# When eight memory pieces are asked for around four row gathers, in a three-stage attention kernel

### Which function is being tuned?

```python
qp = jnp.einsum('bld,ed->ble', q, Wq)
scores = jnp.einsum('bld,bmd->blm', qp, kv)       # kv: ctx_1024, (8, 1024, 256)
idx = jnp.argmax(scores, axis=-1)
mem = jnp.take_along_axis(kv, idx[..., None], axis=1)
mkv = jnp.einsum('bld,ed->ble', mem, Wkv)
mk, mv = jnp.split(mkv, 2, axis=-1)
...
x = x + _L0_xattn_ref(_layernorm(x, axis=-1), ctx_1024, ...)
x = x + _L0_attn_ref(_layernorm(x, axis=-1), ...)
x = x + _L0_ffn_ref(_layernorm(x, axis=-1), ...)
```

### What does the change do?

The sixth and seventh piece (b = 5 and 6) are asked for without waiting; the eighth (b = 7) waits for gather 0 to be issued instead of gather 1. No computation, size or buffer differs.

```diff
             for b in range(B):
 
-                if b == 5:
+                if b == 7:
                     sp.wait_ge(rows_asked, 1)
-                if b == 7:
-                    sp.wait_ge(rows_asked, 2)
                 sp.dma_start(ctxT[:, b], A["ctxT"][b]).then_inc(ld_ctx[b], 16)
```

### Where does the old version spend its time?

One profiled execution on the slowest core, in us unless ns is written; L12 is line 12 of the kernel. 1 busy time (PEld: TensorE's weight loads), 2 busy tenths in 40 slices (PEclk: granted clock), 3 DMA queues, 4 the chain that ended last, 5 costly groups with the idle time before them and its releaser, 6 DMA issues.

```text
span 319.0 us, 6104 instructions
## 1 busy us (share of the span) xinstructions
PE 279.5 (88%) x2448; PEld 211.4 (66%) x2448; DVE 195.8 (61%) x380; ACT 115.7 (36%) x227; POOL 109.0 (34%) x104
## 2 busy tenths in 40 slices
PE   6967966899999996979639999999999999999772
PEld 2523344587588485768527778788888888877662
DVE  3066997836287259534875767456666666666852
ACT  1202345532225245241414745344444343332220
POOL 3011223311013015551332576655555435222421
PEclk9999999999999999799998999999999999999999
DMA  7959029590000004430030373213002000000001
GB/s 232 422 205 370 23 97 420 77 198 1 2 0 2 0 2 98 103 68 0 3 66 0 68 176 77 50 36 64 0 2 68 0 2 2 0 2 0 3 0 66
DMA packets 35515, 23.97 MB, mean 75 GB/s; under 512 B 29848, under 2 KB 33568, under 8 KB 33952
## 3 DMA queue, kind: packets, MB, share of 16 engines
q1 hardware_dynamic: 35296, 23.06, 24.8%
q0 software_dynamic: 192, 0.52, 0.6%
HBM read 23.06 MB, written 0.52 MB: 74 GB/s over the span
## 4 chain that ended last, share of the span: by engine, by line
PE 63%; DVE 20%; issue 4%; DMA 4%; POOL 4%; ACT 2%; SPq 1%; POOLq 0%; DVEq 0%; ACTq 0%
PE banks L622 12%; PE banks L507 8%; PE banks L658 7%; PE banks L710 6%; PE banks L671 5%; PE banks L697 5%; PE banks L514 4%; DMA big<-in_ctxT 4%; PE banks L566 4%; PE banks L425 2%; PE banks L527 2%; DVE PT L1439 2%; PE banks L682 2%; PE banks L554 1%; DVE PT L1445 1%
## 5 line engine op out<-in xcount | busy, mean ns | idle before, releaser
L1169 POOL TENSOR_TENSOR w_lo<-raw,w_hi 128x512 fp32r<-128x512 f32 x32 | 41.2, 1309 | 30.9 <-ACT w_hi L852 30.9
L1178 POOL TENSOR_TENSOR o_lo<-w,o_hi 128x512 fp32r<-128x512 f32 x16 | 20.4, 1276 | 49.4 <-ACT o_hi L852 49.4
L1133 POOL TENSOR_TENSOR E<-E,recip 128x1024 f32<-128x1024 f32 x8 | 15.2, 1902 | 48.1 <-DVE recip L1374 27.6
L507 PE MATMUL banks<-xnT,w 128*128 128x256 f32 x128 | 29.3, 382 | 0.2 <-ACT xnT L852 0.2
L1466 DVE TENSOR_REDUCE mx<-banks 128x8 f32<-128x512 f32 x16 | 11.1, 693 | 25.7 <-PE banks L671 25.7
L989 ACT ACTIVATE w<-banks,qk_bias 128x512 f32<-128x512 f32 x16 | 11.0, 690 | 42.1 <-PE banks L622 42.1
L507 PEld LDWEIGHTS banks<-xnT,w 128*128 128x128 f32 x128 | 23.8, 190 | 3.7 <-issue 0.6
L1158 POOL TENSOR_TENSOR E<-E,recip 128x512 f32<-128x512 f32 x16 | 16.7, 1044 | 20.0 <-DVE recip L1480 20.0
L697 PE MATMUL banks<-PT,V 64*128 64x128 f32 x256 | 18.6, 285 | 5.6 <-ACT PT L852 5.6
L1489 DVE SCALAR_TENSOR_TENSOR w<-banks,v_bias,w 128x1024 f32<-128x1024 f32 x16 | 20.4, 1277 | 4.9 <-PE banks L697 4.9
L622 PE MATMUL banks<-x_hi,w_hi 128*128 128x512 f32 x64 | 22.8, 437 | 0.4 <-ACT V L852 0.4
(11 more groups left out here) (140 smaller groups left out, 577.8 us busy)
## 6 DMA issues: line engine op xcount, KB each, us to landing
big<-in_ctxT SPq DMA_DIRECT2D x8, 1024.0 KB, 8.6
raw<-in_w_qk SPq DMA_DIRECT2D x16, 256.0 KB, 3.8
raw<-in_w_v SPq DMA_DIRECT2D x8, 256.0 KB, 4.0
raw<-in_w_o SPq DMA_DIRECT2D x32, 64.0 KB, 2.3
w<-in_w2q SPq DMA_DIRECT2D x1, 1024.0 KB, 4.9
w<-in_w2k SPq DMA_DIRECT2D x1, 1024.0 KB, 8.2
w<-in_w2v SPq DMA_DIRECT2D x1, 1024.0 KB, 10.2
w<-in_w2o SPq DMA_DIRECT2D x1, 1024.0 KB, 12.2
```

Of the source, the lines that this page charges most:

```text
L507: last = mm(into[:, D * i:D * i + D], w[:, c, j * P:(j + 1) * P], xnT[:, c, 2 * P * pair:2 * P * pair + 2 * P], start=(c == 0), stop=(c == ...
L1169: nc.gpsimd.tensor_tensor(low, whole, high, ALU.subtract).then_inc(w_lo_made, 1)
L1178: nc.gpsimd.tensor_tensor(o_lo[:, h % 2, :], oT[:, h % 2, :], o_hi[:, h % 2, :].bitcast(F32), ALU.subtract)\
```

### How long did it take before?

| | before |
|---|---|
| median of 3 runs | 322.75 us |
| profiled execution | 321.78 us |
| its span | 319.0 us |
| mean granted TensorE clock | 0.989 |
| TensorE busy | 279.5 us (88%) |
| VectorE busy | 195.8 us (61%) |
| memory piece, issue to landing (median) | 8.6 us |
| share of the chain that is waiting for memory pieces | 4% of the span |

### What did the forecast say?

Up to 60 us a chain of short dependent steps was taken to bound the kernel, then TensorE almost without a gap. Sum: 322.75 + 1.9 (match 2 late) + 1.2 (clock) = 325.8 us, range 321.8 to 327.6.

### Faster or slower?

Run time went up by 1.8%.

The changed kernel took 331.05 us as the median of 10 runs (327.44 to 332.99), the kernel before 324.72 us in the same comparison (10 runs, 322.14 to 329.08). The ratio is 1.0176 with a 95% interval of 1.012 to 1.0231: slower by about 5.7 us (0.0176 x 324.7), with 3.9 to 7.5 us inside the interval. The ratio leaves out runs more than 1.5% above the fastest of their kernel, while the two medians over all runs lie 6.3 us apart.

The account below looks back on a forecast made before the run.

Parts of the forecast that it names:

- The clock's term: TensorE idle from 21.5 to 25.5, then granted clock 0.50: up to 1.7 us added to match 2, 1.2 taken as likely.
- the base: Time of the kernel before to which the forecast added its terms: 322.75 us.
- The direction and the mechanism: Early chain: slower, as gather 0 meets pieces' traffic and is used 5.8 us after issue instead of 3.0.
- The wait: Before match 2: gather 0 lands near 25.5, so match 2 starts near 27.8, 1.9 us late; nothing is won back.
- The way to the other side: Gather 0, on its own queue, still lands after 3 us; match 2 starts 0.86 us earlier, giving 321.9 us.

### Why was the prediction right in kind and wrong in size?

The forecast was 325.8 us with a range up to 327.6; the kernel took 331.05. The clock's term was too small, a second fall of the clock was not foreseen, and the base was low.

**The direction and the mechanism held.** The main cause of the slowdown is that gather 0, the small indirect transfer of the first 128 picked rows, is issued while the sixth and seventh memory piece (1 MB each) are still queued. TensorE must have this gather before it may start match 2, a block of 16 long matmuls; it then idles and drops to half clock. The gather was used 6.24 us after its issue, against 3.04 before. With only these two pieces put ahead of it, and the eighth left behind gather 1, it was 6.06 us and the kernel 1.45% slower; with only the eighth moved it was 3.22 us and the ratio to the kernel before 1.0029 (0.9983 to 1.0074), no difference that the times can show. The forecast had counted the eighth piece, asked for right behind the gather, among the traffic that delays it; it had no visible part.

**The wait was sized right.** It was put at 1.9 us for the start of match 2. With TensorE kept busy through the wait by extra matmuls, so that the clock did not fall, match 2 started 2.02 us later than before, and the first long block of the second stage 2.05 and 2.20 us later in two profiles: nothing was won back by gather 1 being there in time, as the forecast had said.

**The step that failed is the clock's term, put at 1.2 us and at most 1.7; it measured 2.4.** The forecast took it from sixteen later matmuls of the kernel before, which had lost 1.7 us (5.38 us instead of 3.72), and charged it to match 2. But those matmuls did not run at half clock throughout: the grant was 0.74 from 128 to 129 us, 0.50 to 131 and 0.78 to 133, which makes 1.7 us lost (0.26 x 1 + 0.50 x 2 + 0.22 x 2):

```profile
128.00:129.00 1.00, 1.00 (x6) 0.82 (x5) 0.97 (x4) 0.00 (x0) 0.00 (x0) 0.74 1.08 243
129.00:131.00 2.00, 2.00 (x6) 1.58 (x5) 1.39 (x4) 0.00 (x0) 1.92 (x2) 0.50 0.87 187
131.00:133.00 2.00, 2.00 (x10) 1.61 (x9) 0.03 (x1) 0.00 (x0) 1.84 (x1) 0.78 0.20 52
```

In the changed kernel it was 0.50 for all the work from 26.2 to nearly 31 us, which makes 2.4 us lost (half of 4.8). The larger part of it fell ahead of match 2: the transposes, the warm-up matmul and the key and value matmuls between the gather and match 2 took 4.05 us instead of 2.16. That is 1.9 us on the critical chain which the forecast did not price; match 2 itself gave 0.35 and 0.5 us in two profiles (4.02 and 4.17 us against 3.67). In the second profile the long block started 4.4 us later than before: 2.0 us of wait, 1.9 us ahead of match 2 and 0.5 us in it. The Trainium skill, "TensorE: Matmul & The Clock Gate", section "Part 1: The HAM clock gate", states that the clock is set by how busy the engine has recently been. The traces agree: the grant fell inside the idle stretch, and stayed at 1.00 there when the stretch was filled.

**A second fall was not foreseen.** In the first profile of the changed kernel the clock was at 0.50 again from 49 to 53 us, and eight score matmuls took 3.68 us where they took 1.94 in the second profile; there the long block started 5.3 us later than before. 4.4 and 5.3 us lie inside the 3.9 to 7.5 us that the interval of the ratio allows. What the rest of the 5.7 us is, if it is anything, stays open: the clock also falls at varying places after 120 us, in the kernel before too. The gain of the extra matmuls is clear in the rows alone; the medians were 2.1 and 2.4 us lower with them, but the intervals of the times overlap.

**The base was low.** The forecast was added to 322.75 us, a median of three; over 10 runs the kernel before had 324.72. That is 2.0 us of the miss of 5.2 us, and no fault of the change. The other 3.2 us are the rise: forecast at 3.1 us, measured at 6.3 between the medians and at 5.7 by the ratio. The base alone does not explain the miss, as a rise of 5.7 us from 322.75 gives 328.4, still beyond 327.6.

**The way to the other side fell.** It was that the gather, having a queue of its own, would still land in 3 us. It came close to that only when little was queued: with the sixth piece alone put ahead it was used after 3.41 us, and the long block started 0.65 us earlier than before in that profile, though the times do not show a gain (ratio 0.9984, 0.9941 to 1.0027).

### What carries over to other kernels?

Before moving a bulk load ahead of a small transfer that the critical chain needs, look at what is still queued when that transfer is issued: here 1.6 MB still to come instead of 0.4 MB turned a gather of 3.4 us into one of 6.1. Price a longer wait of TensorE twice, once as time and once as the clock, and charge the lower clock to everything that runs until it is granted again, the small matmuls right behind the wait first. Where such a wait can't be avoided, extra matmuls that fill it can keep the clock: they made match 2 start 1.9 us earlier here, while the kernel stayed 1.0 to 1.5% slower than before.

### What did the runs show of the hardware that was not expected?

The gather stayed slow although the DMA engines were nearly free on average before it was used: with the eighth piece left behind gather 1, the engines' share was 0.08 from 24 to 25.5 us, and gather 0 was still used only at 25.54 (6.06 us after its issue). Of its 48 packets, 16 went out from 22 to 23 us, 22 from 23 to 24, and the last 10 from 24 to 25, beside the last 6 of the pieces'. So a low mean share does not say that a transfer is through: it ends with its last packets. Which of the 16 engines moved them the views do not show.

A gap in TensorE's work lowered the clock within the gap itself: in the changed kernel TensorE was idle from 21.9 us, the grant was 1.00 until 24.0 and 0.50 from 24.5, and was back at 1.00 only at 31 us, 4.8 us after the work had begun again at 26.2.

One profile tells little of the whole time: with the eighth piece alone moved, the profiled span was 325.8 us at a mean granted clock of 0.953, against 319.0 us at 0.989 before, while the medians of the timed runs lay 0.84 us apart. In that profile the clock was at 0.50 from 47 to 50 us and from 167 to 176 us, among other places.
